# Two graph-attention layers: the remainder behind the gathered sum, and fewer attention gathers ahead

### Which function is being tuned?

```python
def gat_conv(x, src, dst, W, att_src, att_dst, bias):     # N = 10000 nodes, 4 heads of 256
    h = (x @ W).reshape(N, HEADS, HID)
    a_src = jnp.sum(h * att_src, axis=-1)
    a_dst = jnp.sum(h * att_dst, axis=-1)
    e = jax.nn.leaky_relu(a_src[src] + a_dst[dst], NEG_SLOPE)
    m = jax.ops.segment_max(e, dst, num_segments=N)
    e = jnp.exp(e - m[dst])
    s = jax.ops.segment_sum(e, dst, num_segments=N)
    alpha = e / (s[dst] + 1e-16)
    msg = alpha[:, :, None] * h[src]
    return jax.ops.segment_sum(msg, dst, num_segments=N).reshape(N, HEADS * HID) + bias

# x = x + fc(relu(gat2(relu(gat1(layernorm(x))))))        10000 x 512 -> 1024 -> 1024 -> 512
# x = x + experts(layernorm(x))                            Sinkhorn gates, top 1250 of 8 experts
```

### Which lines change?

VectorE's order in layer 2 becomes `own_shares`, `gather`, `low`, where it was `low`, `own_shares`, `gather`. GpSimd's schedule for the attention gathers follows the table GATHERED_BY, at most two tiles a step, in place of three a step at the start of a layer. `att_start` holds 19 tiles in place of 7; in layer 1's end GpSimd also fetches the second layer's destinations of tiles 7 to 18 into a buffer of its own, `dst_more`, and waits for them ahead of the barrier. One semaphore goes (`gate_got`), and three scratch tiles of a path for overfull tiles lie in `near_q`.

```diff
+MORE_BATCHES = 5
+MORE_TILES = BATCHES[MORE_BATCHES][0]
+GATHERED_BY = [(-3, 6), (0, 9), (3, 13), (7, 18), (12, 25), (19, 33), (27, 41)]
...
-        att_start = [dram(f"att_start{n}", (EARLY_TILES * P, ATT)) for n in (1, 2)]
+        att_start = [dram(f"att_start{n}", (MORE_TILES * P, ATT)) for n in (1, 2)]
...
-        m_miss = sbg("m_miss", [P, P])
-        m_hot_t = sbg("m_hot_t", [P, P])
-        m_hot = sbg("m_hot", [P, P])
+        m_miss, m_hot_t, m_hot = (near_q[:, 0, k * P:(k + 1) * P] for k in range(3))
+        dst_more = sbg("dst_more", [P, 2, MORE_TILES - EARLY_TILES, ATT])
...
+        def has_more(k):
+            return len(BATCHES) + EARLY_BATCHES <= k < len(BATCHES) + MORE_BATCHES
+        def gathered_in_slot(n, b):
+            return sum((32 if has_more(k) else 64) * BATCHES[k % len(BATCHES)][1] for k in range(nth_batch(n, b) + 1) if (k - nth_batch(n, b)) % 2 == 0)
+        def gathered_by(i):
+            for (a, first), (b, last) in zip(GATHERED_BY, GATHERED_BY[1:]):
+                if i <= b:
+                    return first + (last - first) * (i - a) // (b - a)
+            return i + 14
...
+                if n == 1:
+                    for t in range(EARLY_TILES, MORE_TILES):
+                        fetch(dst_more[:, 0, t - EARLY_TILES, :], att_start[n], dst_ok[:, 0, t, :], start_end, more_got)
+                        fetch(dst_more[0:C1, 1, t - EARLY_TILES, :], att_start[n], dst_ok[0:C1, 1, t, :], start_end, more_got)
...
-                    upto = min(i + 14 + n, 3 * (i + n) + 12) + 1
+                    upto = gathered_by(i + n) + 1
...
-                        if t >= EARLY_TILES:
+                        if t >= (EARLY_TILES, MORE_TILES)[n]:
                             att_of(n, t, dst_ok, dst_att, att_rows[n], nodes_end)
...
+                    pool.wait_ge(more_got, 32 * (MORE_TILES - EARLY_TILES))
                 overfull(pool, n, overfull_tile)
...
+                    if has_more(g):
+                        dve.wait_ge(more_got, 32 * (MORE_TILES - EARLY_TILES))
+                        there = dst_more[:, :, a - EARLY_TILES:a - EARLY_TILES + m, :]
...
                     copy_out(i - 1, 2)
                     residual(i - 1, 1)
+                    own_shares(i + 1 + n)
+                    gather(i + 1 + n)
                     if n == 1:
                         low(i + 1)
-                    own_shares(i + 1 + n)
-                    gather(i + 1 + n)
```

More of the change, by code:

```diff
@@ L252, in gnn_ffn_kernel @@
         wa_part = sem("wa_part")
-        gate_got = sem("gate_got")
-        gate_summed = sem("gate_summed")
         fc_turned = sem("fc_turned")
@@ L358, in gnn_ffn_kernel @@
         buffers_cleared = sem("buffers_cleared")
+        more_got = sem("more_got")
         rows_made = sem("rows_made")
@@ L568, in columns_of @@
             return min(PER_STEP, EC - t * PER_STEP)
-        def tiles_in_slot(n, b):
-            return sum(BATCHES[k % len(BATCHES)][1] for k in range(nth_batch(n, b) + 1) if (k - nth_batch(n, b)) % 2 == 0)
+        def has_more(k):
[7 more added lines that the diff above has]
+            return i + 14
         def loads_in_slot(n, t):
@@ L620, in _ @@
             sp.dma_start(att_rows_in[2 * KH:2 * KH + KD, :], fcb.rearrange("(k p) -> k p", p=P)).then_inc(att_in[0], 16)
-            sp.dma_start(gate_in[:], gate_w[0].rearrange("(k p) e -> p k e", p=P)).then_inc(gate_got, 16)
+            sp.dma_start(gate_in[:], gate_w[0].rearrange("(k p) e -> p k e", p=P)).then_inc(att_in[0], 16)
             for n in range(KD):
@@ L634, in att_store @@
                 if part == 0:
-                    sp.dma_start(att_start[n].rearrange("(t p) a -> p t a", p=P), att[n][:, 0:EARLY_TILES, :]).then_inc(att_first, 16)
+                    sp.dma_start(att_start[n].rearrange("(t p) a -> p t a", p=P), att[n][:, 0:MORE_TILES, :]).then_inc(att_first, 16)
             def list_of(t):
@@ L869, in _ @@
             halves_end = pool.to_reg(2 * NPAD - 1)
-            start_end = pool.to_reg(EARLY_TILES * P - 1)
+            start_end = pool.to_reg(MORE_TILES * P - 1)
             def fetch(to, rows_of, index, end, got):
@@ L964, in gat_layer @@
                     for b in range(EARLY_BATCHES):
-                        pool.wait_ge(att_got[nth_batch(1, b) % 2], 64 * tiles_in_slot(1, b) - 32 * BATCHES[b][1])
+                        pool.wait_ge(att_got[nth_batch(1, b) % 2], gathered_in_slot(1, b) - 32 * BATCHES[b][1])
+                    pool.wait_ge(more_got, 32 * (MORE_TILES - EARLY_TILES))
                 overfull(pool, n, overfull_tile)
@@ L1203, in _ @@
             pe.matmul(bank(0)[:, 0:1], before[:], before_me[:], start=True, stop=True).then_inc(parts_summed, 1)
-            pe.wait_ge(att_in[0], 48)
+            pe.wait_ge(att_in[0], 64)
             pe.transpose(bank(4)[:, 0:2 * KH + KD], att_rows_in[:], ident[0:2 * KH + KD, 0:2 * KH + KD]).then_inc(att_turned, 1)
-            pe.wait_ge(gate_got, 16)
-            pe.matmul(bank(5)[:, 0:KD * EXPERTS], ones[:], gate_in[:].rearrange("p k e -> p (k e)"), start=True, stop=True).then_inc(gate_summed, 1)
+            pe.matmul(bank(5)[:, 0:KD * EXPERTS], ones[:], gate_in[:].rearrange("p k e -> p (k e)"), start=True, stop=True).then_inc(att_turned, 1)
             for n in range(KD):
@@ L1588, in _ @@
             dve.tensor_copy(fcb_col[:], bank(4)[:, 2 * KH:2 * KH + KD])
-            dve.wait_ge(gate_summed, 1)
+            dve.wait_ge(att_turned, 2)
             dve.tensor_reduce(gate_sum[:], bank(5)[:, 0:KD * EXPERTS].rearrange("p (k e) -> p e k", e=EXPERTS), AX, ALU.add)
@@ L1775, in _ @@
             dve.memset(near_q[:], 0.0)
+            dve.memset(dst_more[:], 0.0)
             dve.drain().then_inc(buffers_cleared, 1)
@@ L1819, in pack_terms @@
                     g = nth_batch(n, b)
-                    dve.wait_ge(att_got[g % 2], 64 * tiles_in_slot(n, b))
+                    dve.wait_ge(att_got[g % 2], gathered_in_slot(n, b))
                     if g >= 1:
```

### What did one profiled run look like?

How to read it: one execution, slowest core, us unless ns; L and a number is a source line. 1 busy time by engine, 2 the same in 40 slices (tenths; PEclk the granted TensorE clock), 3 DMA queues, 4 the chain that set the end, 5 groups by cost and what they waited for, 6 DMA issues and landing times.

```text
span 3085.8 us, 52042 instructions
## 1 busy us (share of the span) xinstructions
PE 2737.2 (89%) x18167; PEld 2578.4 (84%) x18169; DVE 2158.4 (70%) x5389; ACT 1111.7 (36%) x2041; POOL 1447.7 (47%) x1427
## 2 busy tenths in 40 slices
PE   8999999599999999999999578999999994219998
PEld 8999999499999999999999467888888884117776
DVE  6887786577666666666666368888888885886662
ACT  2222222233333333333333135555555553002333
POOL 6760123573344434344312376666666521006776
PEclk9999999799999999999999789999999997559999
DMA  3343554344445444444443246666666664007787
GB/s 115 124 131 127 132 153 135 106 135 114 131 133 134 127 126 132 117 139 116 133 129 112 78 131 186 213 212 208 208 210 212 212 206 166 0 4 129 139 143 134
DMA packets 244399, 431.43 MB, mean 140 GB/s; under 512 B 100134, under 2 KB 120630, under 8 KB 244128
## 3 DMA queue, kind: packets, MB, share of 16 engines
q1 hardware_dynamic: 163728, 292.70, 30.0%
q0 software_dynamic: 80400, 135.28, 19.4%
HBM read 305.86 MB, written 161.42 MB: 151 GB/s over the span
## 4 chain that ended last, share of the span: by engine, by line
PE 59%; DVE 17%; DVEq 8%; issue 6%; POOL 5%; DMA 2%; ACT 2%; ACTq 1%; SPq 1%; POOLq 0%
PE ps L1325 10%; PE ps L1327 10%; PE ps L1326 10%; PE ps L1289 3%; PE ps L1291 3%; PE ps L1290 3%; PE ps L1352 3%; DVE gathered L1946 2%; DVEq L1927 2%; DVEq L1943 2%; POOL att_pair L873 2%; PE ps L1365 2%; PE ps L1366 1%; PE ps L1367 1%; DVE ln_sum L1988 1%
## 5 line engine op out<-in xcount | busy, mean ns | idle before, releaser
L1325 PE MATMUL ps<-w_hi,act_hi 128*128 128x344 f32 x1896 | 619.9, 327 | 0.0
L1327 PE MATMUL ps<-w_hi,act_lo 128*128 128x344 f32 x1896 | 605.7, 319 | 0.0
L1326 PE MATMUL ps<-w_lo,act_hi 128*128 128x344 f32 x1896 | 605.3, 319 | 0.0
L873 POOL DMA_INDIRECT near_h<-h_rows,src_ok x158 | 162.2, 1026 | 643.1 <-DVEq L1927 613.4
L873 POOL DMA_INDIRECT att_pair<-att_rows,src_ok x316 | 307.2, 972 | 159.9 <-issue 95.4
L1103 ACT ACTIVATE act_hi<-ps 128x1024 fp32r<-128x1024 f32 x158 | 161.1, 1019 | 609.4 <-PE ps L1352 609.3
L1339 PE MATMUL ps<-fc_hi,act_hi 128*128 128x256 f32 (+1 forms) x1264 | 364.7, 289 | 0.0
L1341 PE MATMUL ps<-fc_hi,act_lo 128*128 128x256 f32 (+1 forms) x1264 | 363.4, 288 | 0.0
L1340 PE MATMUL ps<-fc_lo,act_hi 128*128 128x256 f32 (+1 forms) x1264 | 363.4, 288 | 0.0
L1325 PEld LDWEIGHTS ps<-w_hi,act_hi 128*128 128x128 f32 x1896 | 357.3, 188 | 1.5
L1327 PEld LDWEIGHTS ps<-w_hi,act_lo 128*128 128x128 f32 x1896 | 356.6, 188 | 0.0
(11 more groups left out here) (393 smaller groups left out, 6072.6 us busy)
## 6 DMA issues: line engine op xcount, KB each, us to landing
own<-h_rows SPq DMA_DIRECT2D x158, 512.0 KB, 4.4
h_rows<-h_out SPq DMA_DIRECT2D x79, 512.0 KB, 2.9
h_rows<-result SPq DMA_DIRECT2D x79, 512.0 KB, 5.2
x_in<-in_x_dram SPq DMA_DIRECT2D x78, 256.0 KB, 3.4
x_plus<-in_x_dram SPq DMA_DIRECT2D x78, 256.0 KB, 3.8
hot_rows<-hots_of SPq DMA_DIRECT2D x79, 192.0 KB, 1.9
hots_of<-hot_rows SPq DMA_DIRECT2D x79, 192.0 KB, 3.6
out_dram<-result SPq DMA_DIRECT2D x40, 256.0 KB
```

The source lines that it names most:

```text
L873: pool.indirect_dma_start(out=to, out_offset=None, in_=rows_of, in_offset=bass.IndirectOffsetOnAxis(ap=index, axis=0), bounds_check=end, o ...
L1325: pe.matmul(cols, act_hi[:, g % 2, a], w2_hi[:, k, w], start=(k == 0), stop=False)
L1326: pe.matmul(cols, act_hi[:, g % 2, a], w2_lo[:, k, w], start=False, stop=False)
L1327: mm = pe.matmul(cols, act_lo[:, g % 2, a], w2_hi[:, k, w], start=False, stop=(k == KH - 1))
```

### How fast was the old version?

| | |
|---|---|
| time, median of 3 | 3089.15 us |
| profiled execution | 3087.49 us, its span 3085.8 us |
| busy: TensorE, VectorE, ScalarE, GpSimd | 89%, 70%, 36%, 47% |
| 600 to 1690 us (layer 1): TensorE, VectorE busy | 1088.02, 729.71 us of 1090 |
| 1760 to 1840 us (start of layer 2): TensorE, VectorE, GpSimd | 55.62, 49.63, 60.77 us of 80; granted clock 0.76 |
| 1940 to 2540 us (layer 2): TensorE, VectorE, ScalarE | 562.60, 483.98, 348.83 us of 600; granted clock 0.98 |
| GpSimd's longest wait at the second barrier | 43.6 us |

### Did it help?

The edit saved 0.75% of the run time.

The kernel took 3064.88 us (median of 4 runs, 3062.01 to 3069.20) against 3089.48 us before (4 runs): the ratio is 0.9925, with a 95% interval from 0.9912 to 0.9937, so it is 24.6 us faster. The profiled execution has a span of 3064.5 us (3085.8 before).

A forecast was written before the change was run, and what follows sets the result against it. GpSimd was taken to bound layer 2's opening steps, VectorE and TensorE to lock each other in the steady ones. Start 20, order 22 and layer 1 1 us: 3089 - 20 - 22 - 1 = 3046 us, range 3026 to 3070.

The forecast's parts named there:

- the start: Opening steps of layer 2, bounded by GpSimd: some 36 us off GpSimd, then VectorE bounds; gain counted as 20 us.
- The share given to the new schedule: First four steps of layer 2: gathers of `att_rows` go from 6, 12, 12, 12 to 8, 2, 2, 2.
- The gain of VectorE's order: Steady steps of layer 2: the gathered sum fills the wait for `act_hi`; 0.3 us in about 75 steps, 22 us.
- The strongest other side: Layer 2: remainder behind the sum lengthens VectorE's loop 0.7 us in 75 steps, 53 us; 3121 us; chance of slower 0.04.
- The barrier: Ahead of layer 2: 24 gathers moved there cost about 31 us of GpSimd, which waited 43.6 us there.
- gain of 0 to 3 us: Layer 1, full on TensorE (1088 of 1090 us): its new schedule gives 0 to 3 us.

### Why was the prediction right in direction and range, and its gain too large?

The forecast was 3046 us, 43 us faster, and the kernel took 3064.88 us, 24.6 us faster. The time lies inside the range of 3026 to 3070 us.

**The main cause of the gain** is twofold. The largest single piece is the start of layer 2. Before, GpSimd needed 62.75 us for the four steps from tile 2's message rows to tile 6's, with up to 12 attention gathers of about 1.3 us in one step. With the destinations of tiles 7 to 18 fetched before the barrier, the same steps took 36.72 us and GpSimd waited for VectorE in each. With VectorE's new order alone they took 63.20 us, and with the gathers' half of the change alone (the new schedule and the destinations ahead, VectorE's old order) 36.48. But part of this is given back later, so that the gathers' half alone made the whole kernel only 7.8 us faster, and VectorE's new order alone made it 14.9 us faster. The Trainium skill, "DMA: Bandwidth & Descriptors", section "SWDGE vs HWDGE vs iDMA", says that a DMA issued from GpSimd has its descriptors computed by software on that engine. The trace agrees: GpSimd is busy 0.92 to 1.02 us for most gathers, with 0.30 us between two. The forecast took 20 us for the start; the gathers' half alone took 20.1 us off the first 14 steps of the layer. Its working was less exact than its sum: it set 36 us less for GpSimd and then 10 to 12 us a step for VectorE. Before, the four steps held 12, 12, 12 and 4 gathers (the 6 that it counted first stand ahead of tile 2's rows) and after the change 2 each, so that 32 gathers or some 42 us went, and a step took 9.2 us.

**The share given to the new schedule was wrong.** The prediction counted the steps' gathers as 8, 2, 2 and 2 in place of 6, 12, 12 and 12 and so credited both the destinations and the table of two tiles a step. With the destinations ahead and the old schedule (6, 6, 6 and 6) the first 14 steps were 25.8 us shorter, against 24.6 with the table. The destinations carry the start, and beside them the table adds nothing to it.

**The term that was left out is what the table costs afterwards.** The prediction had no term for the steps in which the table must catch up. There GpSimd issues eight attention gathers, about 10 us, in front of a tile's message rows, while a step of the kernel lasts 9.9 us. In such a step it also first waits for VectorE, to make the power for the layer norm ahead of the gathers:

```profile
1973.97 1.02 POOL L885 DMA_INDIRECT near_h<-h_rows,src_ok  x1 [0.30 <-issue]
...
1979.77 0.71 POOL L937 TENSOR_TENSOR ln_pow<-ln_pow,half_neg 128x2 f32<-128x2 f32 x1 [3.48 <-DVE ln_pow L2014]
1980.67 1.46 POOL L885 DMA_INDIRECT att_pair<-att_rows,src_ok  x1 [0.19 <-issue]
...
1991.33 1.01 POOL L885 DMA_INDIRECT near_h<-h_rows,src_ok  x1 [0.30 <-issue]
```

So 17.4 us lie between the message rows of two tiles. Over these steps of the changed kernel ScalarE then waited once for message rows, 5.8 us, VectorE waited twice for GpSimd's power, 5.7 us together, and TensorE stood idle 2.54 us and went on at the lower level of its clock. The ten steps behind the first 14 became 7.4 us longer; with the gathers' half alone 9.2 us longer; with the old schedule put back they were 2.9 us shorter, and the kernel took 3055.97 us, 31.6 us faster than before. The table thus costs some 7 to 9 us of the 18 that were missing.

**The gain of VectorE's order was right in its mechanism and too large in its size.** The forecast said that the gathered sum would fill VectorE's wait for ScalarE's `act_hi`, and that TensorE would be released sooner (`own_read`, the signal behind the `own_share` reduction); it counted 0.3 us for each of 75 steps, 22 us. The waits did fall, from 61.6 to 3.1 us and from 26.2 to 1.3 us in 600 us. But the order alone made the kernel 14.9 us faster, 0.2 us a step, which is 7 us less than forecast. Against the waits that went stand new ones in the same 600 us: 33.0 us in 35 places for TensorE's scatter sums (`sums`), which the remainder used to fill, 17.9 us for ScalarE's `msg_hi`, and TensorE's waits for residual adds (10.3 us on one of its two buffers, 2.2 before) and for messages (16.3 us, 8.5 before). The forecast named the wait for the scatter sums and took too little off for it. With the remainder behind the gathered sum only in the closing steps, those in which ScalarE normalises two results ahead of `act_hi`, the kernel took 3054.23 us, so in the other half of the steps the new order cost about 10 us. That order together with the old schedule of gathers was not run.

**The strongest other side** was a VectorE loop longer by 0.7 us in every step and a time of 3121 us. The effect exists in the steps that are not closing ones, but there it is about 0.3 us a step (the 10 us over some 38 steps), less than what the closing steps win.

**The barrier was judged rightly by luck, and layer 1 nearly rightly.** The prediction set 31 us of gathers moved ahead of the barrier against GpSimd's wait of 43.6 us there. The true slack was 31 us, since 12 us passed between GpSimd's last gather and its next one even where GpSimd itself came last. The gap between the layers grew by 0.8 us only. With 14 gathers more moved ahead, 18 us, that gap was 18.3 us longer than before and the kernel took 3079.25 us. Layer 1 from its first tile to its last took 1103.4 us before and 1104.8 us after. The forecast's gain of 0 to 3 us there didn't come.

### What carries over to other kernels?

Move work out of a crowded start into an engine's true slack, and measure that slack with the time that the engine itself needs at the barrier taken off, as this time looks like slack in the list of waits. A schedule that puts work off needs a ledger for the steps in which it is caught up: compare that engine's work there with the length of a step, and look at what queues behind it. When two operations of one engine change places, look at what each one waits for in each kind of step, since the best order may differ between odd and even steps.

### What did the runs show of the hardware?

TensorE ran at the lower level of its clock after a stall of 2.5 us. In the changed kernel, TensorE's timeline around the late message rows, and the first `sums` of the next tile:

```profile
1999.80 1.09 PE L1368 MATMUL ps<-ident,gathered 128*128 128x128 f32 x8
2003.43 0.79 PE L1381 MATMUL ps<-msg_hi,hots_of 128*128 128x512 f32 x1 [2.54 <-DVEq L1947]
2004.03 0.63 PE L1382 MATMUL ps<-msg_lo,hots_of 128*128 128x512 f32 x1
2004.45 0.63 PE L1383 MATMUL ps<-msgq,hots_of 128*128 128x512 f32 x1
...
2018.00 0.50 PE L1381 MATMUL ps<-msg_hi,hots_of 128*128 128x512 f32 x1 [1.33 <-DVEq L1947]
2018.33 0.39 PE L1382 MATMUL ps<-msg_lo,hots_of 128*128 128x512 f32 x1
2018.57 0.39 PE L1383 MATMUL ps<-msgq,hots_of 128*128 128x512 f32 x1
```

After 2.54 us without work the matmuls start 0.42 us apart, and at 2018 us, after a wait of 1.33 us, 0.24 us apart: the lower of the two clock levels, 1.2 GHz, and the higher, 2.4 GHz. The granted clock is 0.50 over 2003.4 to 2008.0 us and 1.00 over 2017.5 to 2020.0. The Trainium skill, "TensorE: Matmul & The Clock Gate", section "HAM oscillation — how this bites in real kernels", tells of a kernel whose waits for DMAs let the clock fall each time, so that the next matmuls run slow; the trace agrees, for one such wait.

The kernel before shows the same in the ten steps from tile 15 to tile 25 of layer 2, those that became 7.4 us longer: TensorE waits 2.55 us for `own_share`, starts again at 2023.80, and the granted clock is 0.50 over 2025 to 2027 us. So only a part of the 7.4 us can be clock. Over the ten steps the granted clock is 0.95 in the changed kernel, 0.97 in the kernel before and 1.00 with the old schedule put back. By an estimate from these shares, 0.05 of 111.5 us against 0.03 of 104.1 us, the clock explains at most some 2.5 us of the 7.4; the rest would be the waits themselves.

The 12.0 to 12.4 us between GpSimd's last gather ahead of the barrier and its first one behind it were also not expected. What they consist of stays open. With VectorE's new order alone, where the first stage is that of the kernel before, the first tile of layer 1 came 2.0 us earlier in its trace, and in the other kernels between 0.3 us earlier and 2.7 us later, so differences of that size ahead of layer 2 are not read as effects of a change.
